# Attention first, then experts on rows routed on the chip into 128-row blocks

### What is the reference?

```python
# x: (8, 128, 128); E = 8 experts, D = 128, H = 256
def cond(x, cat, W, b):              # one 128x128 matrix per batch entry
    return einsum('bsd,bdh->bsh', x, W[cat]) + b[cat][:, None, :]

def attn(x, Wq, bq, Wk, bk, Wv, bv, Wo, bo, Wq_lsr, Wk_lsr):   # 16 heads of 8
    q, k, v = (split_heads(x @ W.T + c) for W, c in ((Wq, bq), (Wk, bk), (Wv, bv)))
    q_lr, k_lr = einsum('bhtd,hdr->bhtr', q, Wq_lsr), einsum('bhtd,hdr->bhtr', k, Wk_lsr)
    scores = where(causal, einsum('bhir,bhjr->bhij', q_lr, k_lr) / sqrt(32), -inf)
    y = einsum('bhij,bhjd->bhid', softmax(scores), v)
    return merge_heads(y) @ Wo.T + bo

def cond2(y, zX, zY, zR):            # second differences with reflected edges
    return zX * lap_x(y) + zY * lap_y(y) + zR * y * (1 - y)

def ffn(x, Wg, W1, W2, W3):          # two of eight experts for each token
    top_vals, top_idx = top_k(x @ Wg, 2)
    weights = sum(softmax(top_vals)[k] * one_hot(top_idx[k], 8) for k in range(2))
    out = 0
    for e in range(8):
        u, v = x @ W1[e], x @ W2[e]
        out += ((u * sigmoid(u) * v) @ W3[e]) * weights[..., e]
    return out

x = x + attn(cond(x, cat, Wc, bc), ...)
x = x + ffn(cond2(x, zX, zY, zR), Wg, W1, W2, W3)
```

### What was edited?

Experts no longer interleave with attention. All 32 attention groups come first, in one loop of steps. Each token's row is written twice (once for each of its two experts), with its gate and its home row. On the chip a rank within the expert is made by a matmul with a triangle of ones; GpSimd scatters the rows by it into a table in DRAM, in which each expert begins at a multiple of 128. This is done in two rounds of two pairs, with at most 15 blocks of 128 rows in a round. A block has one expert: TensorE transposes it, makes both up projections in one float32 matmul of 512 columns with the unsplit weights (the block is the stationary operand, the expert's number is in a register), transposes the 256 hidden columns, and makes two float32 matmuls down. GpSimd scatters each block's rows back to a DRAM table by token; each token's two rows are then read, added to the residual and stored. The splitting of the weights and tokens into high and low parts is gone. The block loop stands behind the attention loop: block n has its up projection in step 33 + n.

```diff
-            def expert_up(f, s):
-                e, c = s // 2, s % 2
-                if s == 0:
-                    pe.wait_ge(dul_cp, f + 1)
-                if s >= 2 or roomy(f, s):
-                    pe.wait_ge(hid_done, SLOTS * f + s - (3 if roomy(f, s) else 1))
-                for i in range(2):
-                    w_hi = w12_hi[:, i, e, 128 * c:128 * c + 128]
-                    w_lo = w12_lo[:, i, e, 128 * c:128 * c + 128]
-                    into = uv_bank(f, s)[:, 2 * T * i:2 * T * i + 2 * T]
-                    mm(into, w_hi, duT_hi[:, :], start=True, stop=False)
-                    mm(into, w_hi, duT_lo[:, :], start=False, stop=False)
-                    last = mm(into, w_lo, duT_hi[:, :], start=False, stop=True)
-                last.then_inc(uv_done, 1)
-            def expert_down(f, s):
-                e, c = s // 2, s % 2
-                pe.wait_ge(hid_done, SLOTS * f + s + 1)
-                if c == 0 and (e >= 2 or roomy(f, s)):
-                    pe.wait_ge(acc_done, E * f + e - 1)
-                for b in range(2):
-                    last = mm(ps_y[e % 2][:, D * b:D * b + D], hidden_of(f, s)[:, b, :], w3_sb[:, e, c, :],
-                              start=c == 0 and b == 0, stop=c == 1, skip_group_check=True)
-                last.then_inc(y_done, 1)
...
+    ROUNDS = 2
+    BLOCKS = 2 * (B // ROUNDS) + E - 1
+    ROWS = 128 * BLOCKS
+    TOKENS = T * B // ROUNDS
+    WIDE = D + 2
+    FIRST = ALL + 1
+    STEPS = FIRST + ROUNDS * BLOCKS + 4
...
+            def fetch_blocks(r, i):
+                first, end = chunk_slots(i)
+                if r:
+                    for j in range(4):
+                        if y_out_count(end - 1, j):
+                            sp.wait_ge(y_out[j], y_out_count(end - 1, j))
+                sp.dma_start(block_in[:, first:end, :],
+                             sorted_in[r][128 * first:128 * end].rearrange("(n s) w -> s n w", s=128))\
+                  .then_inc(block_got[i], 16)
+            def fetch_results(r):
+                for j in range(4):
+                    sp.wait_ge(y_out[j], y_out_count(BLOCKS * (r + 1) - 1, j))
+                if r:
+                    sp.wait_ge(out_done, 32)
+                for q in range(2):
+                    for k in range(2):
+                        first = TOKENS * k + 2 * T * q
+                        sp.dma_start(y_back[:, q, :, k, :],
+                                     token_out[r][first:first + 2 * T].rearrange("(b t) d -> t b d", b=2))\
+                          .then_inc(y_in[q], 16)
+            def store(r):
+                for q in range(2):
+                    p = 2 * r + q
+                    sp.wait_ge(both_sum[q], r + 1)
+                    sp.dma_start(out[2 * p:2 * p + 2].rearrange("b t d -> t b d"), y_back[:, q, :, 0, :])\
+                      .then_inc(out_done, 16)
...
+            def empty_slots():
+                pool.memset(block_in[:, :, :], 0.0).then_inc(c_fill, 1)
+                pool.iota(spare_i[:, :], pattern=[[1, BLOCKS]], base=2 * TOKENS, channel_multiplier=BLOCKS)\
+                    .then_inc(c_home, 1)
+                pool.wait_ge(c_fill, 1)
+                pool.wait_ge(c_home, 1)
+                pool.tensor_copy(block_in[:, :, :].bitcast(I32)[:, :, D + 1:D + 2],
+                                 spare_i[:, :].rearrange("s (n a) -> s n a", a=1)).then_inc(c_fill, 1)
...
+            def scatter_tokens(r, j):
+                if j == 0:
+                    pool.wait_ge(row_done, r + 1)
+                    pool.wait_ge(du_twice, 2 * r + 2)
+                    pool.wait_ge(gate2_done, 4 * r + 4)
+                    pool.wait_ge(fill_out, 16 * ROUNDS)
+                pool.indirect_dma_start(
+                    out=sorted_in[r], out_offset=bass.IndirectOffsetOnAxis(ap=row_u[:, r, j:j + 1], axis=0),
+                    in_=rows[:, 2 * r + j // 4, j // 2 % 2, j % 2, :], in_offset=None).then_inc(scattered[r], 16)
+            def scatter_results(n):
+                r, i = n // BLOCKS, n % BLOCKS
+                pool.wait_ge(y_cp, n + 1)
+                pool.indirect_dma_start(
+                    out=token_out[r],
+                    out_offset=bass.IndirectOffsetOnAxis(ap=block_in[:, i, D + 1:D + 2].bitcast(U32), axis=0),
+                    in_=y_rows[:, n % 4, :], in_offset=None).then_inc(y_out[n % 4], 16)
...
+            def place_tokens(r):
+                def spread(small):
+                    return small.rearrange("t (e a) -> t e a", a=1).to_broadcast([T, E, E])
+                if r == 0:
+                    dve.wait_ge(c_route, 5)
+                dve.wait_ge(rank_mm, r + 1)
+                nc.vector.tensor_tensor(more[:, :, :], spread(ps_o[:, 8 * E:9 * E]), full_f[:, :, :], ALU.is_gt)\
+                    .then_inc(more_done, 1)
+                dve.wait_ge(more_done, r + 1)
+                nc.vector.tensor_reduce(need[:, :], more[:, :, :], AX, ALU.add).then_inc(need_done, 1)
+                dve.wait_ge(need_done, r + 1)
+                nc.vector.tensor_tensor(ahead_of[:, :, :], lower[:, :, :],
+                                        need[:, :].rearrange("t (a e) -> t a e", a=1).to_broadcast([T, E, E]),
+                                        ALU.mult).then_inc(ahead_done, 1)
+                dve.wait_ge(ahead_done, r + 1)
+                nc.vector.tensor_reduce(offset[:, :], ahead_of[:, :, :], AX, ALU.add).then_inc(offset_done, 1)
+                dve.wait_ge(offset_done, r + 1)
+                nc.vector.tensor_tensor(place[:, :, :], ps_o[:, 0:8 * E].rearrange("t (j e) -> t j e", e=E),
+                                        offset[:, :].rearrange("t (a e) -> t a e", a=1).to_broadcast([T, 8, E]),
+                                        ALU.add).then_inc(place_done, 1)
+                nc.vector.tensor_tensor(passed[:, :, :], start_f[:, :, :],
+                                        offset[0:1, 1:E].rearrange("t (a e) -> t a e", a=1)
+                                        .to_broadcast([1, BLOCKS, E - 1]), ALU.is_ge).then_inc(passed_done, 1)
+                dve.wait_ge(place_done, r + 1)
+                nc.vector.tensor_tensor(place_own[:, :, :], place[:, :, :],
+                                        chosen[:, 2 * r:2 * r + 2, :, :].rearrange("t p j e -> t (p j) e"),
+                                        ALU.mult).then_inc(own_done, 1)
+                dve.wait_ge(own_done, r + 1)
+                with nc.allow_low_precision(reason="sums of whole numbers below 2048, exact in float32"):
+                    nc.vector.tensor_reduce(row_u[:, r, :], place_own[:, :, :], AX, ALU.add).then_inc(row_done, 1)
+                    dve.wait_ge(passed_done, r + 1)
+                    nc.vector.tensor_reduce(expert_of[:, r, :], passed[:, :, :], AX, ALU.add).then_inc(expert_done, 1)
+            def silu(n):
+                dve.wait_ge(tanh_done, n + 1)
+                nc.vector.scalar_tensor_tensor(silu_u[:, n % 2, :], tanh_u[:, n % 2, :], 1.0,
+                                               ps_uv[n % 2][:, 0:HID], ALU.add, ALU.mult).then_inc(silu_done, 1)
+            def gate_hidden(n):
+                dve.wait_ge(silu_done, n + 1)
+                if n >= 3:
+                    dve.wait_ge(hid_tr, n - 2)
+                nc.vector.scalar_tensor_tensor(hidden[:, n % 3, :], silu_u[:, n % 2, :],
+                                               block_in[:, n % BLOCKS, D:D + 1], ps_uv[n % 2][:, HID:2 * HID],
+                                               ALU.mult, ALU.mult).then_inc(hid_done, 1)
...
+            def rank_tokens(r):
+                if r == 0:
+                    pe.wait_ge(c_route, 2)
+                pe.wait_ge(chosen_done, 2 * r + 2)
+                each = chosen[:, 2 * r:2 * r + 2, :, :].rearrange("t p j e -> t (p j) e")
+                mm(ps_o[:, 0:8 * E], before_b[:, :], each, start=True, stop=False, skip_group_check=True)
+                for j in range(8):
+                    last = mm(ps_o[:, E * (j + 1):9 * E], ones_b[:, :], each[:, j:j + 1, :].to_broadcast([T, 8 - j, E]),
+                              start=False, stop=j == 7, skip_group_check=True)
+                last.then_inc(rank_mm, 1)
+            def transpose_block(n):
+                r, i = n // BLOCKS, n % BLOCKS
+                pe.wait_ge(block_got[chunk_of(i)], 16 * (r + 1))
+                if n >= 2:
+                    pe.wait_ge(xT_done, n - 1)
+                else:
+                    pe.wait_ge(exp_done, ALL - 1 + n)
+                nc.tensor.transpose(x_bank(n), block_in[:, i, 0:D], ident[:, :]).then_inc(xb_tr, 1)
+            def expert_up(n, e):
+                pe.wait_ge(xT_done, n + 1)
+                if n >= 2:
+                    pe.wait_ge(hid_done, n - 1)
+                mm(ps_uv[n % 2][:, :], x_T[:, n % 3, :], w12[:, :, bass.ds(e, 1), :], start=True, stop=True)\
+                    .then_inc(uv_done, 1)
+            def transpose_hidden(n):
+                pe.wait_ge(hid_done, n + 1)
```

(218 more changed lines are left out.)

701 lines of the change are left out of this document (257 added, 444 removed).

### Where does the old version spend its time?

How to read it: one execution, slowest core, us unless ns; L and a number is a source line. 1 busy time by engine, 2 the same in 40 slices (tenths; PEclk the granted TensorE clock), 3 DMA queues, 4 the chain that set the end, 5 groups by cost and what they waited for, 6 DMA issues and landing times.

```text
span 163.6 us, 3937 instructions
## 1 busy us (share of the span) xinstructions
PE 151.8 (93%) x1313; PEld 126.7 (77%) x1313; DVE 130.4 (80%) x386; ACT 95.6 (58%) x370; POOL 35.9 (22%) x74
## 2 busy tenths in 40 slices
PE   6997799986979999999999999999999999999972
PEld 6774454543668888888988888888888999989972
DVE  3549997899967778779897787798977789888983
ACT  0305698876787777766587777665877533323220
POOL 7923794276121100022010000320100031010000
PEclk9999999999999999999999999999999999999999
DMA  3779769636813750000010000000100000010001
GB/s 95 199 130 359 216 165 204 187 93 148 182 42 82 174 120 2 4 0 0 6 32 0 6 0 0 4 0 0 36 2 2 4 0 0 0 34 4 0 0 32
DMA packets 11214, 10.49 MB, mean 64 GB/s; under 512 B 1514, under 2 KB 10218, under 8 KB 10762
## 3 DMA queue, kind: packets, MB, share of 16 engines
q1 hardware_dynamic: 9722, 9.70, 22.9%
q0 software_dynamic: 320, 0.12, 1.1%
q10 hardware_dynamic: 1152, 0.43, 1.0%
HBM read 8.15 MB, written 2.10 MB: 63 GB/s over the span
## 4 chain that ended last, share of the span: by engine, by line
PE 78%; DVE 13%; issue 3%; DMA 2%; ACT 1%; POOL 1%; DVEq 0%; POOLq 0%; ACTq 0%
PE ps_y L1203 18%; PE ps_uv L1189 10%; PE ps_uv L1190 8%; PE ps_t L1131 8%; PE ps_uv L1191 7%; PE ps_m L1145 5%; PE ps_s L1112 4%; DVE k_head L703 3%; PE ps_s L1119 3%; PE ps_s L1114 2%; DVE probsT L690 2%; DMA cond_b_sb<-in_L_cond_b_dram 2%; DVE neg_max L681 1%; PE ps_uv L1067 1%; PE ps_s L1158 1%
## 5 line engine op out<-in xcount | busy, mean ns | idle before, releaser
L543 ACT ACTIVATE probs<-ps_s,neg_max 128x128 f32<-128x128 f32 x128 | 45.1, 371 | 5.4 <-DVE neg_max L681 4.9
L1189 PE MATMUL ps_uv<-duT_hi,w_hi 128*128 128x256 f32 x104 | 34.1, 328 | 0.0
L1203 PE MATMUL ps_y<-w_sb,hidden 128*128 128x128 f32 x208 | 32.8, 281 | 0.3 <-DVE acc L851 0.3
L828 DVE SCALAR_TENSOR_TENSOR silu_u<-tanh_u,ps_uv 128x256 f32<-128x256 f32 x48 | 20.1, 420 | 14.9 <-ACT tanh_u L575 14.2
L575 ACT ACTIVATE tanh_u<-ps_uv 128x256 f32<-128x256 f32 x52 | 20.1, 387 | 16.7 <-PE ps_uv L1191 15.1
L1190 PE MATMUL ps_uv<-duT_lo,w_hi 128*128 128x256 f32 x104 | 29.2, 281 | 0.0
L1191 PE MATMUL ps_uv<-duT_hi,w_lo 128*128 128x256 f32 x104 | 29.2, 280 | 0.0
L1203 PEld LDWEIGHTS ps_y<-w_sb,hidden 128*128 128x128 f32 x208 | 27.3, 191 | 0.7 <-issue 0.5
L543 ACT ACTIVATION_READ_ACCUMULATOR probs<-ps_s,neg_max 128x1 f32 x128 | 26.9, 211 | 0.0
L554 ACT ACTIVATE probsT<-ps_t 128x512 f32<-128x512 f32 x24 | 14.4, 599 | 17.7 <-PE ps_t L1131 17.7
L1189 PEld LDWEIGHTS ps_uv<-duT_hi,w_hi 128*128 128x128 f32 x104 | 19.6, 188 | 3.8 <-issue 3.6
(11 more groups left out here) (180 smaller groups left out, 251.5 us busy)
## 6 DMA issues: line engine op xcount, KB each, us to landing
w_nat<-in_L_ffn_W_dram SPq DMA_DIRECT2D x2, 1024.0 KB, 7.0
stacks<-q_trip SPq DMA_DIRECT2D x9, 192.0 KB
stacks<-k_trip SPq DMA_DIRECT2D x9, 192.0 KB
k_trip<-qk_parts SPq DMA_DIRECT2D x15, 64.0 KB, 2.1
q_trip<-qk_parts SPq DMA_DIRECT2D x9, 64.0 KB, 2.1
x_nat<-in_x_dram SPq DMA_DIRECT2D x2, 256.0 KB, 3.6
out_dram<-result SPq DMA_DIRECT2D x4, 128.0 KB, 1.8
cond_w_sb<-in_L_cond_W_dram SPq DMA_DIRECT2D x6, 64.0 KB, 3.2
```

What stands on the lines that cost most here:

```text
L543: last = nc.scalar.activation(probs[:, g % 2, c, :], ps_s[g % 2][:, T * c:T * c + T], ACT.Exp, bias=neg_max[:, g % 2, c:c + 1], accum_out= ...
L828: nc.vector.scalar_tensor_tensor(silu_of(f, s), tanh_u[:, s % 2, :], 1.0, uv_bank(f, s)[:, 0:2 * T], ALU.add, ALU.mult).then_inc(silu_done, 1)
L1189: mm(into, w_hi, duT_hi[:, :], start=True, stop=False)
L1203: last = mm(ps_y[e % 2][:, D * b:D * b + D], hidden_of(f, s)[:, b, :], w3_sb[:, e, c, :], start=c == 0 and b == 0, stop=c == 1, skip_group ...
```

### What were the times without the change?

| | |
|---|---|
| Median of three runs | 165.63 us |
| Profiled execution, its own time | 165.31 us |
| Its span in the trace | 163.6 us |
| TensorE matmul busy (PE) | 151.8 us, 93% |
| VectorE busy (DVE) | 130.4 us, 80% |
| ScalarE busy (ACT) | 95.6 us, 58% |
| GpSimd busy (POOL) | 35.9 us, 22% |
| Granted TensorE clock | 1.0 throughout |
| Chain that ended last | 78% PE, 13% DVE, 2% DMA |
| PE busy, 60 to 120 us | 60.0 of 60.0 us |
| PE busy, 140 to 163.6 us | 19.4 of 23.6 us, 165 matmul instructions |

### Faster or slower?

Change in run time: +24.3%.

The changed kernel takes 205.93 us (median of four runs, 204.75 to 207.13) against 165.76 us for the kernel before, a ratio of 1.243 with a 95% interval of 1.234 to 1.251. The time forecast was 177 us. The profiled execution took 207.13 us, its span is 205.4 us, and the mean granted TensorE clock fell from 1.0 to 0.845.

The account below looks back on a forecast made before the run. TensorE bounded the kernel before; now ScalarE was to bound attention, ending near 109 us. Thirty blocks of about 55 us lead to 164, the drain to 169, and some 9 us of tail to 177 us, range 167 to 189.

Parts of the forecast that it names:

- four terms: Whole span: attention to near 109 us, thirty blocks about 55 us, pipeline drain to 169 us, end some 9 us.
- the drain: Behind the thirty blocks: three steps of pipeline drain, taking the time from 164 to 169 us.
- the tail: Behind the last block: scatter, read back, two additions and store in a row, some 9 us instead of one store.
- Attention alone is bound by ScalarE and ends near 109 us: Attention stage: exponentials with sum reads 74 us from 16.8 us, other ScalarE work some 14 us, waits 4 us.
- A block costs 1.8 us: Expert block stage: about 2.1 us of TensorE instructions a block, brought by overlap to some 1.8 us.
- The rival that GpSimd's result scatter sets the pace: Block stage: if GpSimd's scatter costs over 1.8 us a block, the time goes to 190 us; no chance of its own.
- Thirty blocks with the reading of expert numbers take 55 us: Stage behind attention: thirty blocks and the reads of their expert numbers take about 55 us, to 164 us.

### Why was the prediction wrong?

The forecast was slower, 177 us in a range of 167 to 189 us; the direction held and the size did not: 205.9 us. The main cause of the 40 us above the kernel before is that TensorE stands still in serial waits that the routing puts into its program. Three steps from the changed kernel measure it: with the 30 reads of expert numbers set one before each block instead of fifteen in a row it took 185.4 us, 20.5 us less; with the second round's eight GpSimd scatters replaced by one plain store of the unsorted rows besides, 176.7 us, 8.7 us less; with the first round's replaced too, 169.9 us, 6.9 us less. Together that is 36 of the 40 us, each wait counted with the slow matmuls behind it; the last two steps leave the sorting out and do not wait for the ranks either. The last 4 to 5 us were not taken apart; in that last run's trace 11.6 us passed from the last matmul to the end, against 2.9 us before.

The forecast of the span, which measured 205.4 us, added four terms that come to 178 us. Against them attention ended 7 us early (102 instead of 109 us), the stage from there to the end of the last up projection took 86 us instead of 55, the drain behind it 3.6 instead of 5, and the tail 13.6 instead of 9.

- **Attention alone is bound by ScalarE and ends near 109 us.** The forecast end was too late by only 7 us, and that by luck: the last exponential ended at 99.5 us and the attention matmuls behind it at 102 us, but two terms were wrong and offset each other. The forecast added an exponential and the read of its sum, 74 us for all 32 groups; in the trace the read runs under the exponentials, which start some 0.35 us apart, so 128 of them take about 45 us. It allowed 4 us of waits; ScalarE stood idle for 24.7 us ahead of its exponentials, 19.2 of them for VectorE's maxima. In the longest wait, 6.3 us, GpSimd's eight scatters stood ahead of the diffusion terms that TensorE needed before its next scores. Nor was ScalarE the bound: from 20 to 100 us it was busy for 55.6 us and TensorE for 65.9.
- **A block costs 1.8 us.** Nearly right: 1.64 us in the undisturbed stretch, with TensorE full. The rival that GpSimd's result scatter sets the pace did not come: scatters in a row follow one another at 1.26 us.
- **Thirty blocks with the reading of expert numbers take 55 us.** This is the step that failed. Thirty blocks at 1.8 us are 54 us, so it left 1 us for 30 register reads. They made TensorE idle for 16.5 us in two stretches, and without any reads the kernel took 183.5 us, 22 us less. Fifteen reads in 9.07 us are 0.60 us each, and in 7.45 us 0.50 us. The Trainium skill, in "DMA: Bandwidth & Descriptors", section "Latency and other measured facts", gives about 600 ns as the floor of a `tensor_load`. The section does not say whether that means a read into an engine's register. If it does, the first stretch agrees with it, and the second, at 0.50 us, lies below it unless its reads began under older matmuls; no run here settles that.
- **The clock had no term.** Behind an idle stretch TensorE's granted clock was at the lower of its two levels, 1.2 GHz, and an up projection took 2.07 instead of 1.02 us. The Trainium skill says the same in "TensorE: Matmul & The Clock Gate", section "Part 1: The HAM clock gate (the "warmup" mystery)": the idle state is the slow one, and activity releases it. The trace agrees, with a granted clock of 0.65 in the 11 us around the reads, 0.68 in the 4 us behind them and 1.00 after that. The price is small: with transposes set between the reads, so that the clock stayed up, the kernel took 201.9 us, 4.0 us less, although the two rows of reads became 1.6 us longer. In that run the mean clock rose from 0.845 to 0.909 for these 4.0 us, so a low mean is mostly a mark of the idle time. What the clock cost behind the other waits (0.63 from 145 to 150 us, behind the wait for the scattered rows) is not shown by itself.
- **The turn between the rounds had no term either.** The second round's rows can be scattered only when the last pair is through, and eight scatters at 1.26 us, their landing (2.28 us) and the read of the first block (1.91 us) are longer than the first round's blocks can cover. TensorE waited 6.9 us there and 2.7 us more before the last eight blocks, whose buffer came free only with the first round's last result scatter.
- **The tail takes 9 us.** It took 13.6 us from the last matmul to the end: two result scatters stood in a row on GpSimd, and four reads were issued one after another, before the additions could begin.

One reading of mine fell too. Moving the first round's scatters later on GpSimd was to free attention; the kernel took 209.6 us against 205.9, no gain (the ratios' intervals, 1.248 to 1.273 and 1.234 to 1.251, overlap). TensorE's wait for the diffusion terms shrank from 8.5 to 3.1 us, and its wait for the rows of the blocks grew from 9.6 to 18.9 us. The chain of eight scatters is on the path wherever it stands on that engine; replacing it by a store is what removed it.

Where did the saved work go? The routing cut the expert work to 49 us of TensorE, but placed all of it behind attention, which leaves TensorE partly idle: it was busy for 65.9 of the 80 us from 20 to 100 us, at a mean clock of 0.88, and waited by turns for the other engines. Before, experts filled that idle time, and from 60 to 120 us TensorE had no gap. Even with the reads spread and neither round's rows sorted by GpSimd the kernel, at 169.9 us, was not faster than before, with a ratio of 1.030 (1.024 to 1.035).

### What carries over to other kernels?

Cost a routed kernel by its chain, not by its matmuls: for each hand-over (rank, scatter, read back, register) write down what the busiest engine can do meanwhile, and where the answer is nothing, add its whole length. Put a register read directly ahead of the instruction that needs it, with older work still queued, rather than all reads in one row. When moving a long piece of work on a side engine, look at who waits for it at the new place as well; here only taking it out shortened the chain. And before adding up the durations of an engine's instructions, look on its timeline whether they overlap.

### What did the hardware show that was not expected?

- A register read on TensorE costs 0.50 to 0.60 us when fifteen stand in a row, and almost nothing alone: 30 of them left 1.0 us of idle time when each stood before its block's up projection, against 16.5 us in rows, and that kernel took 1.9 us more than one without reads.
- An indirect scatter of 128 rows kept GpSimd busy for 0.96 us, the next began 1.26 us after it, and a scatter's data landed 2.2 to 2.3 us (median) after its issue.
- ScalarE's read of an exponential's sum, 0.2 us, ran under the exponentials around it: these took 0.37 us each and started some 0.35 us apart.
- The pair of float32 instructions of 512 columns was spaced 0.86 us ahead of the next instruction at the upper clock, not the 1.0 us that two rows of 0.51 us busy time each had suggested.
